# Layer-norm statistics of a four-layer graph network: the small chain on GpSimd instead of VectorE

**Profiler page.** How to read it: one execution, slowest core, us unless ns; L and a number is a source line. 1 busy time by engine, 2 the same in 40 slices (tenths; PEclk the granted TensorE clock), 3 DMA queues, 4 the chain that set the end, 5 groups by cost and what they waited for, 6 DMA issues and landing times. The chain is left out here.

```text
span 4529.9 us, 68089 instructions
## 1 busy us (share of the span) xinstructions
PE 2802.4 (62%) x14714; PEld 2152.2 (48%) x14714; DVE 3908.0 (86%) x13244; ACT 2118.8 (47%) x4441; POOL 2556.6 (56%) x2693
## 2 busy tenths in 40 slices
PE   0047877778768425644332776776777777627885
PEld 0035666666656324522212565555555556515664
DVE  4059999999997688848788999999999999789995
ACT  0025665656556323423231555555555555614555
POOL 1767777677742447477753555454554544355765
PEclk9999899999988657867765888888888888858988
DMA  2024444444436455422213111111111111032210
GB/s 88 1 74 138 152 145 148 149 143 152 144 129 189 134 142 147 139 79 61 63 35 109 38 56 49 49 56 49 52 52 49 56 49 51 22 100 61 67 38 23
DMA packets 310564, 393.48 MB, mean 87 GB/s; under 512 B 63491, under 2 KB 217206, under 8 KB 310033
## 3 DMA queue, kind: packets, MB, share of 16 engines
q1 hardware_dynamic: 270418, 320.82, 22.0%
q0 software_dynamic: 40000, 71.07, 6.2%
HBM read 205.16 MB, written 187.99 MB: 87 GB/s over the span
## 5 line engine op out<-in xcount | busy, mean ns | idle before, releaser
L163 PE MATMUL bk_O<-sh_mats,bk_g 128*128 128x128 f32 x3136 | 562.7, 363 | 399.9 <-DVE bk_t2p L1759 399.2
L163 PEld LDWEIGHTS bk_O<-sh_mats,bk_g 128*128 128x128 f32 x3136 | 546.3, 275 | 418.1 <-issue 416.4
L1534 POOL TENSOR_TENSOR bk_n<-bk_n,sh_ln_g 128x512 f32<-128x512 f32 x98 | 142.8, 1457 | 722.9 <-ACT bk_n L299 722.9
L299 ACT ACTIVATE bk_n<-bk_t1p,bk_norm_result 128x128 f32<-128x128 f32 x392 | 161.5, 482 | 539.9 <-DVE bk_norm_result L277 539.9
L1616 PE MATMUL bk_G<-bk_tT,sh_mats 128*128 128x512 f32 x784 | 353.4, 593 | 0.0
L690 ACT ACTIVATE fr_x2h<-fr_pre,fr_norm_result 128x128 f32<-128x128 f32 x392 | 161.5, 482 | 313.9 <-DVE fr_norm_result L277 313.9
L1664 ACT ACTIVATE bk_g<-bk_G,sh_vcols 128x512 f32<-128x512 f32 x392 | 267.6, 687 | 48.8 <-PE bk_G L1616 46.3
L155 PE MATMUL fr_D<-sh_ident,fr_x 128*128 128x128 f32 x392 | 74.4, 319 | 228.3 <-DVE fr_x L293 228.1
L217 DVE BATCH_NORM_STATS2 fr_stats<-fr_pre 128x6 f32<-128x128 f32 x784 | 215.5, 286 | 0.0
L1616 PEld LDWEIGHTS bk_G<-bk_tT,sh_mats 128*128 128x128 f32 x784 | 141.7, 191 | 141.1 <-issue 140.8
L572 POOL TENSOR_TENSOR fr_x1b<-fr_x,shf_l1b 128x512 f32<-128x512 f32 x98 | 126.1, 1287 | 137.9 <-DVE fr_x L293 137.9
(11 more groups left out here) (369 smaller groups left out, 11063.3 us busy)
## 6 DMA issues: line engine op xcount, KB each, us to landing
x2h<-fr_x2h SPq DMA_DIRECT2D x98, 512.0 KB, 3.0
bk_xh<-x2h SPq DMA_DIRECT2D x98, 512.0 KB
fr_xin<-in_x SPq DMA_DIRECT2D x98, 256.0 KB, 3.3
h<-fr_h SPq DMA_DIRECT2D x98, 256.0 KB, 3.1
x<-fr_x SPq DMA_DIRECT2D x98, 256.0 KB, 2.0
out<-bk_x SPq DMA_DIRECT2D x98, 256.0 KB, 2.1
x_ends<-fr_x_ends SPq DMA_DIRECT2D x100, 128.0 KB, 3.1
e_ends<-x_ends SPq DMA_DIRECT2D x25, 512.0 KB, 4.3
```

The source lines that it names most:

```text
L163: last = pe.matmul(tile(out, j), tile(operand, j), matrix, start=(n == 0), stop=(n == len(pairs) - 1))
L299: last = act.activation(tile(out, j), tile(in_, j), ACT.Identity, bias=shift, scale=rstd)
L1534: pool.tensor_tensor(n2[it.slot][:, :], n2[it.slot][:, :], sh.ln2_g_4[:, :], ALU.mult)\
```

**Starting point.**

| | before |
|---|---|
| median of three runs | 4527.56 us (4525.51 to 4528.86) |
| span of the profiled execution | 4529.9 us |
| PE busy | 2802.4 us (62%) |
| DVE (VectorE) busy | 3908.0 us (86%) |
| ACT (ScalarE) busy | 2118.8 us (47%) |
| POOL (GpSimd) busy | 2556.6 us (56%), without the issue pauses of its gathers |

**Task.**

```python
def _layernorm(x, axis=-1, eps=1e-05):
    m = jnp.mean(x, axis=axis, keepdims=True)
    v = jnp.var(x, axis=axis, keepdims=True)
    return (x - m) / jnp.sqrt(v + eps)
...
    x = _layernorm(x + _L0_gnn_ref(x, edge_index, ...), axis=-1)      # GCN, twice segment_sum
    x = _layernorm(x + _L1_gnn_ref(x, edge_index, edge_attr_128, ...), axis=-1)  # GINE
    x = _layernorm(x + _L2_gnn_ref(x, edge_index, edge_attr_16, ...), axis=-1)   # GAT and batch norm
    x = _layernorm(x + _L3_gnn_ref(x, edge_index, ...), axis=-1)      # max-diff, update, layer norms, GELU FFN
```

**Change tried.** The chain moves to GpSimd's program, as nine instructions at a fixed place in its step: ahead of its other work in `fr`, `bk` and `be`, behind the issue of the gathers in the edge stages. `pow` with a tensor of -0.5 takes the place of the guess and the Newton rounds. The mean is no longer kept: VectorE applies with multiply and add as ScalarE does. `bn_stats` waits until the chain of the step before is done with its buffer.

```diff
-NORM_LINKS = 8 + RSQRT_LINKS + 1
+NORM_LINKS = 9
...
-    def take(self, ve, step, which, buf, chain):
+    def take(self, ve, step, which, buf):
+        chains = min(step.i, self.last + 1) if isinstance(step.i, int) else step.i
+        if not isinstance(chains, int) or chains > 0:
+            ve.wait_ge(self.sem, chains * NORM_LINKS)
         for j in range(TILES):
             last = ve.bn_stats(self.stats[step.offset % 2][:, which * TILES + j, :], tile(buf, j))
-            if j < TILES - 1:
-                next(chain, None)
         return last
...
-        ve.tensor_tensor(mean, s[:, :, 1], s[:, :, 4], ALU.add).then_inc(self.sem, 1)
...
-        for k in range(3):
-            ve.wait_ge(self.sem, base + 10 + 3 * k)
-            ve.tensor_tensor(t, rstd, rstd, ALU.mult).then_inc(self.sem, 1)
...
+        for sem, item in applied:
+            if item:
+                need(pool, sem, item)
...
+        pool.tensor_tensor(self.sums[:, :, :], s[:, :, 1:3], s[:, :, 4:6], ALU.add).then_inc(self.sem, 1)
+        pool.tensor_tensor(d, s[:, :, 1], s[:, :, 4], ALU.subtract).then_inc(self.sem, 1)
+        pool.wait_ge(self.sem, base + 2)
+        pool.tensor_tensor(shift, self.sums[:, :, 0], self.half[:, :], ALU.mult).then_inc(self.sem, 1)
+        pool.tensor_scalar(v, self.sums[:, :, 1], 1.0 / P, EPS, ALU.mult, ALU.add).then_inc(self.sem, 1)
+        pool.tensor_tensor(d, d, self.half[:, :], ALU.mult).then_inc(self.sem, 1)
+        pool.wait_ge(self.sem, base + 5)
+        pool.tensor_tensor(d, d, d, ALU.mult).then_inc(self.sem, 1)
+        pool.wait_ge(self.sem, base + 6)
+        pool.tensor_tensor(v, v, d, ALU.add).then_inc(self.sem, 1)
+        pool.wait_ge(self.sem, base + 7)
+        pool.tensor_tensor(rstd, v, self.half[:, :], ALU.pow).then_inc(self.sem, 1)
+        pool.wait_ge(self.sem, base + 8)
+        pool.tensor_tensor(shift, shift, rstd, ALU.mult).then_inc(self.sem, 1)
...
-            mean, rstd, _ = self.columns(step, which, j)
-            last = ve.tensor_scalar(tile(out, j), tile(in_, j), mean, rstd, ALU.subtract, ALU.mult)
+            rstd, shift = self.columns(step, which, j)
+            last = ve.tensor_scalar(tile(out, j), tile(in_, j), rstd, shift, ALU.mult, ALU.add)
...
             @block.gpsimd
             def _(pool):
                 def step(st):
+                    norms.chain(pool, st, [(q["meas2"], st.item(MM4 + 1)), (q["meas1"], st.item(MM2 + 1))],
+                                [(q["x2_done"], st.item(NORM2 + 2)), (q["x1_done"], st.item(NORM1 + 2))])
                     if it := st.item(MM1):
```

More of the change, by code:

```diff
@@ L204, in __init__ @@
         self.stats = scope.ring("stats", 2, (P, cols, 6))
-        self.work = scope.sb("norm_work", [P, 4, cols])
-        self.result = scope.ring("norm_result", 2, (P, 3, cols))
+        self.sums = scope.sb("norm_sums", [P, cols, 2])
+        self.work = scope.sb("norm_work", [P, 2, cols])
+        self.half = scope.sb("norm_half", [P, cols])
+        self.result = scope.ring("norm_result", 2, (P, 2, cols))
         self.sem = scope.sem("norm_link")
@@ L212, in prepare @@
             ve.memset(self.stats[k][:, :, :], 1.0).then_inc(self.init, 1)
-        ve.wait_ge(self.init, 2)
-    def take(self, ve, step, which, buf, chain):
+        ve.memset(self.half[:, :], -0.5).then_inc(self.init, 1)
+        ve.wait_ge(self.init, 3)
+    def take(self, ve, step, which, buf):
+        chains = min(step.i, self.last + 1) if isinstance(step.i, int) else step.i
+        if not isinstance(chains, int) or chains > 0:
+            ve.wait_ge(self.sem, chains * NORM_LINKS)
         for j in range(TILES):
@@ L217, in take, with chain @@
             last = ve.bn_stats(self.stats[step.offset % 2][:, which * TILES + j, :], tile(buf, j))
-            if j < TILES - 1:
-                next(chain, None)
         return last
-    def chain(self, ve, step, measured):
+    def chain(self, pool, step, measured, applied):
         if isinstance(step.i, int) and step.i > self.last:
             return
+        if isinstance(step.i, int) and step.i == 0:
+            pool.wait_ge(self.init, 3)
         for sem, item in measured:
             if item:
-                need(ve, sem, item)
+                need(pool, sem, item)
@@ L232, in chain @@
                 break
+        for sem, item in applied:
+            if item:
+                need(pool, sem, item)
         base = step.i * NORM_LINKS
         s = self.stats[(step.offset - 1) % 2]
-        t, v, half, d = (self.work[:, k, :] for k in range(4))
-        mean, rstd, shift = (self.result[step.offset % 2][:, k, :] for k in range(3))
+        d, v = self.work[:, 0, :], self.work[:, 1, :]
+        rstd, shift = self.result[step.offset % 2][:, 0, :], self.result[step.offset % 2][:, 1, :]
@@ L237, in chain @@
         if not isinstance(base, int) or base > 0:
-            ve.wait_ge(self.sem, base)
-        ve.tensor_tensor(mean, s[:, :, 1], s[:, :, 4], ALU.add).then_inc(self.sem, 1)
[L240 to L263, removed]
-        for k in range(3):
-            ve.wait_ge(self.sem, base + 10 + 3 * k)
-            ve.tensor_tensor(t, rstd, rstd, ALU.mult).then_inc(self.sem, 1)
[L268 to L279, removed]
+            pool.wait_ge(self.sem, base)
+        pool.tensor_tensor(self.sums[:, :, :], s[:, :, 1:3], s[:, :, 4:6], ALU.add).then_inc(self.sem, 1)
+        pool.tensor_tensor(d, s[:, :, 1], s[:, :, 4], ALU.subtract).then_inc(self.sem, 1)
+        pool.wait_ge(self.sem, base + 2)
+        pool.tensor_tensor(shift, self.sums[:, :, 0], self.half[:, :], ALU.mult).then_inc(self.sem, 1)
@@ L287, in columns @@
         c = which * TILES + j
-        return [self.result[step.offset % 2][:, k, c:c + 1] for k in range(3)]
+        return [self.result[step.offset % 2][:, k, c:c + 1] for k in range(2)]
     def apply_vector(self, ve, step, which, out, in_):
         for j in range(TILES):
-            mean, rstd, _ = self.columns(step, which, j)
-            last = ve.tensor_scalar(tile(out, j), tile(in_, j), mean, rstd, ALU.subtract, ALU.mult)
+            rstd, shift = self.columns(step, which, j)
+            last = ve.tensor_scalar(tile(out, j), tile(in_, j), rstd, shift, ALU.mult, ALU.add)
         return last
@@ L297, in apply_scalar @@
         for j in range(TILES):
-            _, rstd, shift = self.columns(step, which, j)
+            rstd, shift = self.columns(step, which, j)
             last = act.activation(tile(out, j), tile(in_, j), ACT.Identity, bias=shift, scale=rstd)
@@ L688, in step @@
                         for j in range(TILES):
-                            _, rstd, shift = norms.columns(st, 1, j)
+                            rstd, shift = norms.columns(st, 1, j)
                             last = act.activation(wide(x2h[it.slot], 0)[:, j, :], tile(pre2[it.slot], j), ACT.Identity,
@@ L700, in step @@
                 def step(st):
-                    chain = norms.chain(ve, st, [(q["meas2"], st.item(MM4 + 1)), (q["meas1"], st.item(MM2 + 1))])
                     if it := st.item(SUM):
@@ L723, in step @@
                           .then_inc(q["pre1_done"], 1)
-                        next(chain, None)
                         need(ve, q["pre1_done"], it)
-                        norms.take(ve, st, 0, pre1[it.slot], chain).then_inc(q["meas1"], 1)
+                        norms.take(ve, st, 0, pre1[it.slot]).then_inc(q["meas1"], 1)
                     if it := st.item(MM4):
@@ L732, in step @@
                           .then_inc(q["pre2_done"], 1)
-                        next(chain, None)
                         need(ve, q["pre2_done"], it)
-                        norms.take(ve, st, 1, pre2[it.slot], chain).then_inc(q["meas2"], 1)
-                    for _ in chain:
-                        pass
+                        norms.take(ve, st, 1, pre2[it.slot]).then_inc(q["meas2"], 1)
                     if it := st.item(NORM1):
@@ L962, in step @@
                         src.issue(pool, it)
+                    norms.chain(pool, st, [(q["meas"], st.item(T_SUM + 1))],
+                                [(q["x1_done"], st.item(NORM + 2))])
                 run_steps(pool, CHUNKS, LAGS, R, step)
@@ L999, in step @@
                 def step(st):
[L1000 to L1004, removed]
                     if it := st.item(T_SUM):
@@ L1016, in step @@
                                                            op0=ALU.mult, op1=ALU.add)
-                            if j < TILES - 1:
-                                next(chain, None)
                         last.then_inc(q["pre_done"], 1)
-                        next(chain, None)
                         need(ve, q["pre_done"], it)
-                        norms.take(ve, st, 0, pre[it.slot], chain).then_inc(q["meas"], 1)
+                        norms.take(ve, st, 0, pre[it.slot]).then_inc(q["meas"], 1)
                     if it := st.item(T_SRC):
@@ L1071, in step @@
                         src.issue(pool, it)
```

(33 more changed lines are left out.)

**Predicted.** VectorE was taken to set the node stages' pace, with GpSimd not free; at 3.3 us a chain, +180, +150, -100 and +50 sum to +280 us, so 4810 us, range 4560 to 5080, slower by over 0.2% given 0.83.

**Outcome.** The kernel now needs 11.5% more time.

The changed kernel takes 5051.72 us (median of four runs, 5049.68 to 5052.58) against 4528.21 us before: 1.1155 times as long, 95% interval 1.1139 to 1.1171, or 523.5 us more. The forecast was 4810 us.

A forecast was written before the change was run, and what follows sets the result against it.

The forecast's parts named there:

- The sum: Whole kernel: +180 first node stage, +150 gather stages, -100 second node stage, +50 last edge stage, together +280 us.
- Step one: First node stage: VectorE sets the pace, GpSimd waits only 1.51 us; step 12.5 us against 10.7, +180 us over about 100 steps.
- Step two: Two gather stages that normalise: GpSimd hardly waits for VectorE, so about 3 us more on some 50 steps, +150 us.
- The row that I took for "no waiting": Edge stages: four tiles' gathers follow each other on GpSimd, with at most 0.3 us of waiting for VectorE in 25 chunks.
- Step three: Second node stage: chain in a loop with VectorE's last statistics, about 14 us against 15.0, -100 us over 100 steps.
- Step four: Last edge stage: GpSimd is nearly full, so the chain adds 50 us.
- The forecast's own way to the other side: Chain costs only 2 us: second node stage -350 us, first +50, edge stages +100, about 4330 us; faster given 0.14.

**Why the direction was right and the size too small.**

**What costs the time.** The main cause of the 523.5 us is the power on GpSimd. With the power replaced by a multiplication, and all else of the change kept, the kernel took 4427.5 us, 624 us less than the changed kernel and 102 less than the one before. So the move of the chain alone is worth about -102 us, and the power costs 624. With the power done twice the kernel took 5719.6 us, 668 more than the changed kernel. The power takes 1.08 us for 4 columns, 1.67 for 8, 2.91 for 16 and 3.69 for 20, against 0.2 to 0.5 us for any other link (one small operation of the chain): its time grows by some 0.16 us with every column, and the stages have 4 columns for each norm of a step.

**The sum.** The forecast was 280 us more, with one price of 3.3 us for every chain. It was about 240 us short. In the first node stage it was 37 us too low and in the gather stages 43 too high, which is luck in the sum; what is missing lies in the second node stage (142 us) and the last edge stage (107), where the chains are the longest. The measured time is inside the range, near its upper end.

**Step one: the kernel is bound by VectorE, but GpSimd has little room in the first node stage.** Right. GpSimd's 9.1 us of other work and a chain of 3.6 us, forecast as 9.2 and 3.3, give a step of 12.7 us where it was 10.7, with no wait for VectorE left on GpSimd. The stage took 217 us more; 180 were forecast. Of these 217, 158 went away without the power. The other 59 are the rest of the chain: without the power it takes 2.1 us a step (907.11 to 909.20 in the trace of that run), and GpSimd had only 1.51 us free.

**Step two: the gather stages.** The price of the chain was nearly right, but the two stages were forecast too high: 150 us forecast and 107 measured. The chain takes 2.9 us (1868.06 to 1870.99 in the trace of the changed kernel), and the usual step of GpSimd grew by 3 us or more, from 5.7 to 8.8 us in the one stage and from 7.0 to 10.3 in the other. What the forecast left out is that GpSimd ran ahead of the rest in these stages and waited at their ends. Its waits before the next stage's gathers, two before and two after the change:

```profile
1699.06 0.18 POOL L772 COPY e_src_idx<-sh_src_row 128x4 int32<-128x4 int32 x1 [38.49 <-POOLq L123]
...
1928.54 0.18 POOL L772 COPY e_src_idx<-sh_src_row 128x4 int32<-128x4 int32 x1 [38.02 <-SPq L1234]
```

```profile
1969.83 0.18 POOL L742 COPY e_src_idx<-sh_src_row 128x4 int32<-128x4 int32 x1 [9.07 <-POOLq L123]
...
2249.93 0.18 POOL L742 COPY e_src_idx<-sh_src_row 128x4 int32<-128x4 int32 x1 [9.13 <-SPq L1186]
```

These waits fell by 58 us together. The row that I took for "no waiting" shows only the idle time just before the gathers themselves.

**Step three: the second node stage gains 100 us.** This is the step that failed: the stage took 42 us more. The loop that I named is there (chain, GpSimd's product, VectorE's additions and statistics, next chain). Moving the chain behind GpSimd's product, which takes the product out of that loop, brought the stage from 1604.6 to 1391.4 us, with the power still in it. But I put one price of 3.3 us on every chain, and here the chain takes 5.1 us, because the power has 16 columns. The loop came to 15.6 us and not 14: the missing 1.8 us of the chain account for it. Without the power the loop is 12.9 us and the stage 255 us faster than before. (The step before the change is 15.3 us in the median of the stage, not the 15.0 of the one step that I read.)

**Step four: the last edge stage, +50 us.** Measured +157. It was named as nearly full on GpSimd, and it is full: a step goes from 17.3 to 23.2 us, by a chain of 20 columns that takes 6.1 us. It was given no price of its own. A step before and a step after, on GpSimd:

```profile
4245.10 1.27 POOL L1534 TENSOR_TENSOR be_n<-be_n,sh_ln_g 128x512 f32<-128x512 f32 x1
...
4262.42 1.26 POOL L1534 TENSOR_TENSOR be_n<-be_n,sh_ln_g 128x512 f32<-128x512 f32 x1
```

```profile
4690.29 1.26 POOL L1499 TENSOR_TENSOR be_n<-be_n,sh_ln_g 128x512 f32<-128x512 f32 x1
...
4707.39 0.26 POOL L243 TENSOR_TENSOR be_norm_sums<-be_stats 128x40 f32<-128x40 f32 x1
...
4709.68 3.58 POOL L254 TENSOR_TENSOR be_norm_result<-be_norm_work,be_norm_half 128x20 f32<-128x20 f32 x1
...
4713.52 1.26 POOL L1499 TENSOR_TENSOR be_n<-be_n,sh_ln_g 128x512 f32<-128x512 f32 x1
```

**The rivals.** That the move itself is the loss (nine links in a fixed order, and the two engines holding each other up) falls with the run without the power, which is faster than the kernel before. It holds for a part: even in that run the first node stage is 59 us slower than before, the gather stages 62 and the last edge stage 31, and only the gain of 255 us in the second node stage outweighs them. That the power might hide in GpSimd's waits falls with the run that does it twice: in the second node stage GpSimd waits 2.40 us a step, and still 313 us were added for some 110 powers of 2.9 us, since the wait is part of the loop and not a reserve. The forecast's own way to the other side, a chain of only 2 us and a kernel of about 4330 us, failed by the power: without it the chain takes 2.1 to 2.4 us in the node stages, and the kernel is indeed faster than before, if by half as much as that.

**What holds the gain down.** The loop of the second node stage also contains time in which VectorE is held up inside its instructions. A VectorE addition that reads two 128x512 tiles took 1.74 us beside a GpSimd addition that started 0.08 us before it. It took 0.68 us where the product was put ahead of the chain and only a small link ran beside it, and that link took 0.54 us where it takes 0.22 in the changed kernel. The Trainium skill says on the page "SBUF — State Buffer", section "Who interferes with whom", that VectorE and GpSimd share a pair of ports as an exclusive lock. For these two additions the trace agrees. Four VectorE tiles of the norm's application took 1.11 us before the change, in this row:

```profile
3307.71 1.11 DVE L293 TENSOR_SCALAR bk_x<-bk_x3p,bk_norm_result 128x128 f32<-128x128 f32 x4
```

In the changed kernel they took 2.87 us, and 5.08 with the product ahead of the chain, where four GpSimd additions and products ran beside them, 1.27 us each, one for each tile. How much the kernel would gain without these waits wasn't tried.

**What to carry over.**

Price the one unusual operation of a change by itself and by its size, before the sum: an operation that no row shows may cost ten times its neighbours. Ask of each stage whether the engine that takes over the work is full there or sits in a loop with the one relieved; in both cases nearly every microsecond that is added comes back (313 us for 110 powers of 2.9 us), even where the engine shows idle time. Only a lead that the engine waits off at the end of a stage took some of it up here. Within a loop the order of the program counts as much as the work: taking one product that does not need the chain ahead of it gave back 231 of the 523 us.

**What was not expected of the hardware.**

The power takes 13 times as long as a multiplication of the same 16 columns (2.91 against 0.22 us), and it does so in every run that has it (2.894 to 2.941 us for 16 columns in the changed kernel, with the power done twice and with the product ahead of the chain).

It does not hold up VectorE as a GpSimd addition or product of 512 columns does. Where the product was put ahead of the chain, VectorE's copy of a 128x512 tile falls into the power (3303.79 in 3303.41 to 3306.32) and takes 0.41 us. This is so for 87 of the 98 copies of the second node stage; the other 11 ran beside small links. In the changed kernel nearly all of them run beside GpSimd's products and additions of 512 columns. The copies, minimum, median and longest in ns, with the product ahead of the chain and in the changed kernel:

```profile
L1684 DVE COPY bk_x3l<-bk_x3k x98: 407/408/413, 2797.7 to 4079.3; 128x512 f32<-128x512 f32 x98
```

```profile
L1684 DVE COPY bk_x3l<-bk_x3k x98: 408/584/591, 2798.3 to 4294.4; 128x512 f32<-128x512 f32 x98
```

The page "SBUF — State Buffer" of the Trainium skill says in the section "SBUF: two separate sides" that the shared pair is held for the whole instruction. For GpSimd's additions and products of 512 columns the trace agrees; for its power it does not, and the measurement decides.
